# Recommender tower: the last cross step sums in another PSUM bank, and the dense layers start with half the batch in eight banks

**Profiler page.** The page is one execution under the profiler, slowest core; times in us unless marked ns, Lnnn a source line. Parts: engine busy times, 40 slices in busy tenths (PEclk is TensorE's granted clock), DMA queues, the critical chain, the costliest instruction groups (busy, mean ns, idle before and its releaser), DMA issues.

```text
span 1277.6 us, 11788 instructions
## 1 busy us (share of the span) xinstructions
PE 1164.4 (91%) x3800; PEld 719.0 (56%) x3800; DVE 1090.4 (85%) x689; ACT 561.6 (44%) x607; POOL 881.1 (69%) x560
## 2 busy tenths in 40 slices
PE   0027999999999999999999999999999999999979
PEld 0004565666656666656666566666566665666546
DVE  2018999999999999999999999999999999999971
ACT  0003544444544444444445444444444454444434
POOL 6745887888878786878788887877785555443210
PEclk9998999999999999999999999999999999999989
DMA  7789798888889888888888998888888978986110
GB/s 150 170 202 215 168 248 227 222 231 253 214 227 254 231 245 220 218 224 248 225 224 224 254 245 234 217 235 242 209 221 229 251 210 225 243 219 154 36 44 1
DMA packets 205885, 265.38 MB, mean 208 GB/s; under 512 B 71506, under 2 KB 83858, under 8 KB 204995
## 3 DMA queue, kind: packets, MB, share of 16 engines
q1 hardware_dynamic: 146368, 176.83, 50.4%
q10 hardware_dynamic: 49472, 85.23, 28.1%
q0 software_dynamic: 9984, 2.58, 1.8%
HBM read 261.83 MB, written 9.51 MB: 212 GB/s over the span
## 4 chain that ended last, share of the span: by engine, by line
PE 83%; DVE 5%; DMA 3%; POOL 3%; issue 3%; SPq 2%; ACT 1%; DVEq 0%; ACTq 0%
PE z_ps L561 32%; PE z_ps L508 12%; PE z_ps L537 8%; PE z_ps L526 8%; PE z_ps L528 7%; PE z_ps L553 4%; PE z_ps L545 4%; PE z_ps L546 4%; POOL emb L453 3%; DVE s_low L871 2%; SPq L348 2%; DVE prod L861 1%; DMA x_rep<-x_scratch 1%; DVE prod_ps L847 1%; DMA x_scratch<-x_scratch 1%
## 5 line engine op out<-in xcount | busy, mean ns | idle before, releaser
L478 POOL TENSOR_TENSOR plow<-prod,p_high 128x1024 fp32r<-128x1024 f32 x128 | 304.6, 2386 | 228.6 <-ACT p_high L679 227.5
L561 PE MATMUL z_ps<-prod,w 128*128 128x512 f32 x1024 | 460.0, 592 | 0.0
L670 ACT CAST s_high<-prod_ps 128x1536 fp32r<-128x1536 f32 (+1 forms) x192 | 249.6, 1300 | 476.9 <-DVE prod_ps L847 383.7
L861 DVE TENSOR_TENSOR prod<-x_pair,x_dup 128x2048 f32<-128x2048 f32 x192 | 437.7, 2280 | 0.0
L453 POOL DMA_INDIRECT emb<-tbl,ids_all x312 | 302.8, 971 | 113.3 <-issue 106.7
L871 DVE TENSOR_TENSOR s_low<-prod_ps,s_high 128x1536 fp32r<-128x1536 f32 (+1 forms) x192 | 302.4, 1575 | 46.7 <-ACT s_high L670 46.7
L847 DVE TENSOR_TENSOR prod_ps<-x_pair,x_dup 128x1536 f32<-128x1536 f32 (+1 forms) x192 | 304.2, 1584 | 20.3 <-ACT x_dup L694 3.5
L561 PEld LDWEIGHTS z_ps<-prod,w 128*128 128x128 f32 x1024 | 193.7, 189 | 194.4 <-issue 184.0
L508 PE MATMUL z_ps<-x_shift,w 128*128 128x512 f32 x372 | 171.0, 597 | 89.5 <-DVE x_shift L890 87.4
L526 PE MATMUL z_ps<-s_high,w_hi 128*128 128x512 f32 x512 | 227.9, 445 | 12.1 <-ACT s_high L670 6.2
L462 POOL TENSOR_TENSOR x_shift<-x_shift,x_rep 128x1536 f32<-128x1536 f32 x58 | 202.0, 3488 | 0.4
(11 more groups left out here) (80 smaller groups left out, 598.4 us busy)
## 6 DMA issues: line engine op xcount, KB each, us to landing
x_pair<-x_scratch ACTq DMA_DIRECT2D x194, 256.0 KB, 6.1
x_shift<-x_scratch SPq DMA_DIRECT2D x60, 768.0 KB
x_pair<-x_scratch SPq DMA_DIRECT2D x90, 512.0 KB, 7.2
x_pair<-x_scratch ACTq DMA_DIRECT2D x128, 192.0 KB, 5.4
x_pair<-x_scratch SPq DMA_DIRECT2D x60, 384.0 KB, 6.1
x_rep<-x_scratch SPq DMA_DIRECT2D x186, 78.0 KB
x_pair<-x_scratch SPq DMA_DIRECT2D x30, 256.0 KB, 7.0
tail_a<-x_scratch SPq DMA_DIRECT2D x93, 64.0 KB, 13.1
```

The lines of the kernel that those rows point to most:

```text
L478: nc.gpsimd.tensor_tensor(plow[:, at:at + 2, :], prod[:, at:at + 2, :], p_high[:, 2 * j:2 * j + 2, :].bitcast(FP32), ALU.subtract).then_in ...
L561: last = nc.tensor.matmul(z_ps[l][:, :], w_32[:, plain_at(l, t), :], prod[:, U_SLOT[k] + t - a, :], start=False, stop=False)
L670: nc.scalar.copy(s_high[:, g % 2, 0:b - a, :], prod_ps[:, 0:b - a, :]).then_inc(s_hs, 1)
L861: nc.vector.tensor_tensor(prod[:, at:at + b - a, :], x0_pair[:, s % 2, a:b, :], x_in(l, s)[:, :].unsqueeze(1).to_broadcast([S, b - a, N]), ...
```

**Timings so far.**

- median of 3 runs: 1277.24 us (1275.61 to 1277.92)
- the profiled execution: 1279.47 us, span 1277.6 us, mean TensorE clock 0.991
- TensorE matmul busy (PE): 1164.4 us, 91% of the span
- VectorE busy (DVE): 1090.4 us, 85%
- GpSimd busy (POOL): 881.1 us, 69%
- ScalarE busy (ACT): 561.6 us, 44%

**Task.**

```python
e = jnp.stack([tbl_f[ids[:, f]] for f in range(39)], axis=1)       # 1024 x 39 x 16
xk, direct = e, []
for i, (W, b) in enumerate(((w0, b0), (w1, b1), (w2, b2))):
    z = jax.nn.relu(jnp.einsum('bhd,bkd,hks->bsd', e, xk, W) + b[None, :, None])
    if i < 2:
        xk = z[:, :64, :]; direct.append(z[:, 64:, :])
    else:
        direct.append(z)
z = jnp.sum(jnp.concatenate(direct, axis=1), axis=-1)              # 1024 x 256
h = jnp.concatenate([z, dense_ctx], axis=1)                        # 1024 x 272
h = jnp.maximum(h @ W_top1 + b_top1, 0.0)                          # 1024 x 512
h = jnp.maximum(h @ W_top2 + b_top2, 0.0)                          # 1024 x 256
y = h @ W_top3                                                     # 1024 x 1
```

**Change tried.** Layer 2 of step 31 sums into z_ps[0] instead of z_ps[2], after a wait for layer 0's last use of that bank. The transposes of the dense inputs move from behind the last place into it, between s_highs of the third group and p_lows, and write the banks of layers 1 and 2. The logits' high and low parts for the first 512 rows of the batch lie in x_shift's memory and are made apart from those of the other 512; TensorE's first half of dense layer 1 waits for these alone. ScalarE makes the high part of w_t2 after direct(2, 31) instead of before the transposes. mlp_ps has eight banks instead of three, so that no tile of dense layer 1 waits for an emptied bank of an earlier one.

```diff
-    mlp_ps = [z_ps[l][:, :] for l in range(3)]
+    mlp_ps = [z_ps[1][:, :], z_ps[2][:, :], xd[2][:, :]] + [prod_ps[:, t, :] for t in range(SMAX)] + [xd[1][:, :], z_ps[0][:, :]]
...
+    def z_of(l, s):
+        return z_ps[0] if (l, s) == (2, STEPS - 1) else z_ps[l]
...
# TensorE, the places; every matmul of a place now writes z_of(l, ORDER[n][1])
-                if l == 2 and s:
+                if l == 2 and 0 < s < STEPS - 1:
                     pe.wait_ge(s_r[2], s)
+                if l == 2 and s == STEPS - 1:
+                    pe.wait_ge(s_r[0], STEPS)
                 s_highs(l, n, 0)
...
                 s_highs(l, n, 2)
+                if n == len(ORDER) - 1:
+                    dense_transposes()
                 p_lows(l, n)
                 plain(l, n, 1)
                 s_lows(l, n, 2)
...
# TensorE, dense layer 1
-            pe.wait_ge(s_r[0], STEPS)
-            pe.wait_ge(s_r[1], STEPS)
-            pe.wait_ge(s_x[2], STEPS)
-            dense_transposes()
...
-                pe.wait_ge(s_mlo, 7 + nb)
+                pe.wait_ge(s_mlo, (6, 9)[nb])
                 for m in range(J1 // 128):
                     if n == 2:
+                        pe.wait_ge(s_pu, NPROD * (len(ORDER) - 1))
+                    if n == 3:
+                        pe.wait_ge(s_ls, NS * len(ORDER))
+                    if n == 6:
+                        pe.wait_ge(s_pu, NPROD * len(ORDER))
+                    if n == 7:
                         pe.wait_ge(s_r[2], STEPS)
-                    if n >= MR:
-                        pe.wait_ge(s_mr, n - MR + 1)
...
# ScalarE, after the places
-            nc.scalar.copy(w_t2_hi, w_t2).then_inc(s_mhi, 1)
             for r in range(2):
                 act.wait_ge(s_dtr, r + 1)
-                nc.scalar.copy(dense_t[:, r * MN:(r + 1) * MN], z_ps[r][0:DROWS, :]).then_inc(s_mhi, 1)
+                nc.scalar.copy(dense_t[:, r * MN:(r + 1) * MN], mlp_ps[r][0:DROWS, :]).then_inc(s_mhi, 1)
+            act.wait_ge(s_l0, STEPS)
+            act.wait_ge(s_s01, STEPS)
+            nc.scalar.copy(logit_hi[0][:, 0, :], logit01[:, 0:MN]).then_inc(s_mhi, 1)
+            act.wait_ge(s_s2, STEPS - 1)
+            nc.scalar.copy(logit_hi[0][:, 1, :], logit2[:, 0:MN]).then_inc(s_mhi, 1)
             act.wait_ge(s_pu, NPROD * len(ORDER))
-            act.wait_ge(s_s01, STEPS)
-            nc.scalar.copy(logit_hi[:, 0, :], logit01).then_inc(s_mhi, 1)
-            act.wait_ge(s_s2, STEPS - 1)
-            nc.scalar.copy(logit_hi[:, 1, 0:MN], logit2[:, 0:MN]).then_inc(s_mhi, 1)
+            nc.scalar.copy(logit_hi[1][:, 0, :], logit01[:, MN:B]).then_inc(s_mhi, 1)
             act.wait_ge(s_us, NS * len(ORDER))
             direct(2, STEPS - 1)
+            nc.scalar.copy(w_t2_hi, w_t2).then_inc(s_mhi, 1)
             act.wait_ge(s_s2, STEPS)
-            nc.scalar.copy(logit_hi[:, 1, MN:B], logit2[:, MN:B]).then_inc(s_mhi, 1)
+            nc.scalar.copy(logit_hi[1][:, 1, :], logit2[:, MN:B]).then_inc(s_mhi, 1)
```

More of the change, by code:

```diff
@@ L114, in build @@
     x_rep = sb("x_rep", [S, len(U0), N])
+    shift_ptr = nc.sbuf_base
     x_shift = sb("x_shift", [S, TILES0, N])
+    shift_parts = nc.alloc_sbuf_tensor_at("shift_parts", [S, TILES0, N], FP32R, offset=shift_ptr)
     tail_a = sb("tail_a", [S, N])
@@ L182, in build @@
     h2 = odd[:, 4 * B:6 * B].rearrange("p (m b) -> p m b", m=2)
-    logit_hi = odd_parts[:, 6 * B:8 * B].rearrange("p (k b) -> p k b", k=2)
-    logit_lo = odd_parts[:, 8 * B:10 * B].rearrange("p (k b) -> p k b", k=2)
+    late = odd_parts[:, 6 * B:8 * B].rearrange("p (k b) -> p k b", b=MN)
+    logit_hi, logit_lo = (shift_parts[:, 0:2, :], late[:, 0:2, :]), (shift_parts[:, 2:4, :], late[:, 2:4, :])
     rest = plow[:, :, :].rearrange("p r n -> p (r n)")
@@ L524, in s_highs @@
                     w, x = split_at(l, t), s_high[:, slot, t - a, :]
-                    nc.tensor.matmul(z_ps[l][:, :], w_hi[:, w, :], x, start=(t == 0), stop=False)
+                    nc.tensor.matmul(z_of(l, ORDER[n][1])[:, :], w_hi[:, w, :], x, start=(t == 0), stop=False)
                     if t < LAST:
-                        nc.tensor.matmul(z_ps[l][:, :], w_lo[:, w, :], x, start=False, stop=False)
+                        nc.tensor.matmul(z_of(l, ORDER[n][1])[:, :], w_lo[:, w, :], x, start=False, stop=False)
             def s_lows(l, n, k):
@@ L536, in s_lows @@
                     w = (w_lo if t == LAST else w_hi)[:, split_at(l, t), :]
-                    last = nc.tensor.matmul(z_ps[l][:, :], w, s_low[:, slot, t - a, :], start=False, stop=(t == LAST))
+                    last = nc.tensor.matmul(z_of(l, ORDER[n][1])[:, :], w, s_low[:, slot, t - a, :], start=False, stop=(t == LAST))
                 last.then_inc(s_us, 1)
@@ L544, in p_highs @@
                     w, x = split_at(l, t), p_high[:, t - PG[0], :]
-                    nc.tensor.matmul(z_ps[l][:, :], w_hi[:, w, :], x, start=False, stop=False)
-                    last = nc.tensor.matmul(z_ps[l][:, :], w_lo[:, w, :], x, start=False, stop=False)
+                    nc.tensor.matmul(z_of(l, ORDER[n][1])[:, :], w_hi[:, w, :], x, start=False, stop=False)
+                    last = nc.tensor.matmul(z_of(l, ORDER[n][1])[:, :], w_lo[:, w, :], x, start=False, stop=False)
                 last.then_inc(s_uph, 1)
@@ L552, in p_lows @@
                         pe.wait_ge(s_lp, g_p(n, (t - PG[0]) // 2))
-                    last = nc.tensor.matmul(z_ps[l][:, :], w_hi[:, split_at(l, t), :],
+                    last = nc.tensor.matmul(z_of(l, ORDER[n][1])[:, :], w_hi[:, split_at(l, t), :],
                                             plow[:, P_SLOT[n % 2] + t - PG[0], :], start=False, stop=False)
@@ L560, in plain, with dense_transposes @@
                 for t in range(a, b):
-                    last = nc.tensor.matmul(z_ps[l][:, :], w_32[:, plain_at(l, t), :], prod[:, U_SLOT[k] + t - a, :],
+                    last = nc.tensor.matmul(z_of(l, ORDER[n][1])[:, :], w_32[:, plain_at(l, t), :], prod[:, U_SLOT[k] + t - a, :],
                                             start=False, stop=False)
                 last.then_inc(s_uu, 1)
+            def dense_transposes():
+                pe.wait_ge(s_dense, 48)
+                pe.wait_ge(s_eye, 16)
+                pe.wait_ge(s_r[1], STEPS)
+                pe.wait_ge(s_x[2], STEPS)
+                pe.wait_ge(s_r[2], STEPS - 1)
+                for r in range(2):
+                    for j in range(4):
+                        last = nc.tensor.transpose(mlp_ps[r][0:DROWS, j * CHUNK:(j + 1) * CHUNK],
+                                                   dense_in[:, 4 * r + j, :], eye)
+                    last.then_inc(s_dtr, 1)
             pe.wait_ge(s_w32, 32)
@@ L597, in _ @@
                         layer0_tail(first)
[L599 to L606, removed]
             def in_parts(ps, w, x, first=False, stop=False):
@@ L629, in _ @@
                         in_parts(ps, (w_t1_hi[:, k, js], w_t1_lo[:, k, js]),
-                                 (logit_hi[:, k, cols], logit_lo[:, k, cols]), first=(k == 0))
+                                 (logit_hi[nb][:, k, :], logit_lo[nb][:, k, :]), first=(k == 0))
                     nc.tensor.matmul(ps, w_t1_hi[0:DROWS, 2, js], dense_t[:, cols],
@@ L704, in direct @@
                         act.wait_ge(s_s2, s)
-                    nc.scalar.activation(direct2[:, :], z_ps[2][:, :], ACT.Relu, bias=bias[:, 2:3]).then_inc(s_r[2], 1)
+                    nc.scalar.activation(direct2[:, :], z_of(2, s)[:, :], ACT.Relu, bias=bias[:, 2:3]).then_inc(s_r[2], 1)
             def next_factor(n):
@@ L933, in _ @@
             low_part(s_mhi, 2, w_t1_hi[c, 2, :], w_t1[c, 2, :], w_t1_hi[c, 2, :], s_mlo)
-            low_part(s_mhi, 3, w_t2_lo, w_t2, w_t2_hi, s_mlo)
             for r in range(2):
                 cols = slice(r * MN, (r + 1) * MN)
-                low_part(s_mhi, 4 + r, dense_t[b, cols], z_ps[r][b, :], dense_t[b, cols], s_mlo)
-            low_part(s_mhi, 6, logit_lo[:, 0, :], logit01, logit_hi[:, 0, :], s_mlo)
-            low_part(s_mhi, 7, logit_lo[:, 1, 0:MN], logit2[:, 0:MN], logit_hi[:, 1, 0:MN], s_mlo)
+                low_part(s_mhi, 3 + r, dense_t[b, cols], mlp_ps[r][b, :], dense_t[b, cols], s_mlo)
+            low_part(s_mhi, 5, logit_lo[0][:, 0, :], logit01[:, 0:MN], logit_hi[0][:, 0, :], s_mlo)
+            low_part(s_mhi, 6, logit_lo[0][:, 1, :], logit2[:, 0:MN], logit_hi[0][:, 1, :], s_mlo)
+            low_part(s_mhi, 7, logit_lo[1][:, 0, :], logit01[:, MN:B], logit_hi[1][:, 0, :], s_mlo)
             sum_direct(2, STEPS - 1)
-            low_part(s_mhi, 8, logit_lo[:, 1, MN:B], logit2[:, MN:B], logit_hi[:, 1, MN:B], s_mlo)
+            low_part(s_mhi, 8, w_t2_lo, w_t2, w_t2_hi, s_mlo)
+            low_part(s_mhi, 9, logit_lo[1][:, 1, :], logit2[:, MN:B], logit_hi[1][:, 1, :], s_mlo)
             n = 0
```

**After the run.** Change in run time: -0.75%.

The kernel after takes 1266.93 us (median of 4 runs, 1265.03 to 1268.49) against 1276.42 us (4 runs, 1274.79 to 1277.92). The ratio is 0.9925, with a 95% interval of 0.9908 to 0.9942: 9.5 us off, between 7.4 and 11.7 us.

What follows compares the result with a forecast made beforehand. TensorE was taken to set the pace at the end. Dense layer 1 beginning 8.6 us sooner and 2.8 us of clock sum to 11.4 us off, giving 1265.8 us, with 1263.6 to 1268.8 as the range.

Steps and rivals of the forecast that it cites:

- The last place: End game on TensorE: starts near 1217.9 without the 5.90 us bank wait, ends near 1236.1 us instead of 1240.4.
- Dense layer 1: Behind the last place: begins near 1236.2 us instead of 1244.77, 8.6 us sooner, with first-half operands already split.
- The low clock at the start of the dense layers: First 14 or 15 matmuls, with no long stop before them, cost 0.23 us instead of 0.43, some 2.8 us.
- Eight banks: Dense layers' tiles: eight banks by themselves bring little, since at full clock ScalarE kept up with three.
- The strongest way to a slower kernel: Low clock from the last place's short waits through dense layers: 20.8 us back, near 1287 us; slower given 0.02.
- The sum: End of the kernel: 8.6 us from the earlier dense layer 1 and 2.8 us of clock, 11.4 us off.

**Why the prediction was right.**

The main cause of the gain is that TensorE, which sets the pace at the end, no longer stands still twice: it had waited 5.90 us for ScalarE to empty layer 2's bank and 3.52 us for casts and low parts ahead of dense layer 1, and each stop was followed by products at half clock. From the clearing of the dense weights' memory to the end of the kernel the traces show 64.40 us before and 52.75 us after, 11.65 us less. Of this, 9.42 us of long waits went and 1.80 us of short ones came (0.59, 0.53 and 0.68 us), so 7.62 us are waiting; the other 4.03 us are put down to the clock. With both waits of the kernel before filled with useless products, which brings no operand and no bank sooner, that length fell by 4.40 us, so the clock's part is shown by itself, and the two figures for it agree to 0.4 us.

- The last place was to end 4.3 us sooner, at 1236.1 us instead of 1240.4 and with the transposes now inside it, since VectorE's low part of the second group would not come sooner, although the place began 5.9 us sooner. Measured from the clearing: the last product of the place starts 4.0 us sooner. TensorE did wait for that low part, 0.68 us. The other bank for the last place, put in alone, brought dense layer 1 forward by 4.89 us and took 1276.19 us to 1271.14 us.
- Dense layer 1 was to begin 8.6 us sooner; it began 8.57 us sooner (31.57 to 23.00 us behind the clearing). The operands of the first half of the batch were to be ready by then: their last low part ended at 1232.44 us, 1.0 us ahead of TensorE, which began without a gap. Both the start on half the batch and the early transposes are needed for it: with the first half waiting for the second half's parts too, it began 3.74 us later, and with the transposes put back behind the last place 3.02 us later.
- The low clock at the start of the dense layers was to be worth 2.8 us; the dense layers took 32.83 us before and 29.75 us after, 3.1 us less. With the first half waiting for all parts the low clock came back in the trace, and cost 2.7 us there; but the timed median rose by only 3.5 us, no more than the 3.7 us by which dense layer 1 began later, so in the timed runs the low clock may have cost little; their scatter is too wide to say.
- Eight banks were to bring little: with three, the kernel took 1266.03 us against 1266.93 us, inside the scatter, and the length was 52.70 us instead of 52.75.
- The strongest way to a slower kernel, that the low clock comes in the short waits and stays, did not happen: over waits of 0.53 to 0.68 us the granted clock stayed at 1.00.

The forecast was 11.4 us off and 1265.8 us; the timed gain is 9.5 us (7.4 to 11.7) and the time 1266.93 us. The sum was right for the traced executions, 11.4 against 11.65 us, and 1.9 us above the timed gain, though within its interval. That the time itself came within 1.1 us is in part luck: the forecast started from a median of 1277.24 us, and the kernel before, timed beside the kernel after, took 1276.42.

The term that looks too large is the clock's, 2.8 us. The useless products give back 4.40 us against the trace of before, but only 1.8 us (0.4 to 3.3) in timed runs, and 7.62 us of waiting with 1.8 us of clock make 9.4 us, an estimate that meets the timed 9.5. The execution of before that was read took 1279.47 us, and of 32 timed runs of that kernel none took longer. So the waits carry most of the gain, and the low clock seems to cost an average execution less than the traced one. No other execution of before was traced, so that isn't shown. One small part was never tried by itself: ScalarE's cast of dense layer 2's weights, which moved behind its last emptying of a bank.

The Trainium skill, in "TensorE: Matmul & The Clock Gate", section "What's actually happening", states that the array's clock has two levels, 1.2 and 2.4 GHz, set by how busy the engine has been, and that the point of the change to the higher one varies from run to run. The traces agree on the levels: products of high and low parts come at 0.43 or 0.23 us and at nothing lasting between. They show the fall moving as well: it lay inside the wait (granted clock 0.69 and 0.83 over the wait), near its end (0.90 and 0.94), or behind it, after six products.

**What to carry to other kernels.**

Where the last stages run in a chain on one engine, look at each wait of that engine for what it truly needs: here a free bank instead of the one that a busy ScalarE empties late, half of the operands instead of all, and an input that is ready early taken ahead of time, so that an in-order engine doesn't queue other casts behind it. A stop of 3.5 us or more on TensorE cost more than its length in every trace here, because some of the work behind it ran at half clock. Count both, but give the second a range from almost nothing up: it was 1.4 to 3.1 us a stop in the traces, and 1.8 us (0.4 to 3.3) for both stops together in the timed runs. And before a difference of two traces is given to a change, take off what they differ by ahead of the first changed instruction, 2.75 us here.

**What the runs showed of the hardware.**

- In the traced executions stops of 3.52, 3.57, 5.90 and 5.91 us all led to the low clock; those of 2.88 us and shorter did not. But the same stop of 3.52 us cost 3.1 us before and 1.65 us with the bank alone (dense layers of 32.83 and 31.40 us against 29.75), and the same stop of 5.9 us was followed by 3.4 us of low clock in one trace and by 6.1 us in another. The part of the low time that falls into the stop costs nothing.
- The clock can fall after the work has begun again: six products at or near 0.23 us, one at 0.39, then seven at 0.43 us.
- What a stop costs may differ from one execution to the next: with one of 3.57 us, the traced execution lost 2.7 us to the clock besides beginning dense layer 1 3.7 us later, but four of six timed ones were only 2.9 to 4.1 us longer in all than the median of the kernel after.
- 35 products of 512 columns that nobody reads, in waits that nobody can shorten, cost nothing and kept the clock at 1.00 in the trace: 4.4 us less there, 1.8 us (0.4 to 3.3) in timed runs.
